# Decoder kernel on one core: a cross attention stage of its own with the sums inverted in 128 partitions, causal attention's pieces dealt over eight slots, key stores on SyncE and values' loads on GpSimd

### What is the reference?

```python
# layer 0, self-attention: 32 heads of 16, 8 key and value heads, rotary embedding, no mask
scores = jnp.einsum('bkgqd,bkld->bkgql', qg, k) * SCALE
attn = jax.nn.softmax(scores, axis=-1)
out = jnp.einsum('bkgql,bkld->bkgqd', attn, v)
# layer 0, cross attention: 8 heads of 64 rows; q = layer norm of x, k = v = context, all [B, 512, 512]
qk = jnp.einsum('bhdq,bhdl->bhql', qh, kh) * scale
sm = jax.nn.softmax(qk, axis=-1)
ret = gamma * jnp.einsum('bhql,bhdl->bhdq', sm, vh)
# layer 1, self-attention: 16 heads of 32, 4 key and value heads, causal
scores = jnp.einsum('bqhgd,bkhd->bhgqk', qg, k) * scale
scores = jnp.where(causal, scores, -jnp.inf)
attn = jax.nn.softmax(scores, axis=-1)
y = jnp.einsum('bhgqk,bkhd->bqhgd', attn, v)
```

### What was edited?

- Cross attention gets a function of its own, `cross_phase`, with a pipeline of eight steps. The row of sums is sent by DMA into a tile of 128 partitions with 4 elements each, inverted there in one instruction, stored to memory, and loaded back as a broadcast over 64 partitions. GpSimd issues the store of the inverses, the loads of x, of the inverses and of the values, and the store of the result; SyncE issues the loads of queries and keys, the maxima and the sums. TensorE's program puts the second half of a unit's weighted sum into the next step.
- Causal attention takes the sixteen score pieces of the first pass in an order that mixes widths, two a slot over eight slots, and splits the weighted sum in eight pieces, values and sums apart, some in the next unit's step. The transposed maxima go to a buffer of the scores instead of that of the output.
- In both projections SyncE issues the stores of the keys, ScalarE those of the queries.
- In the first self-attention GpSimd issues the loads of the values, SyncE the rest.

The diff; tile and semaphore declarations, fills and counts that go with it are left out.

```diff
@@ -232,6 +232,13 @@
                     t, q = st.item(3), st.slot(3)
                     sp.wait_ge(qkv_ready, t + 1)
                     sp.dma_start(v_out[bass.ds(t * P, P), :], qkv[q][:, NQK:NALL]).then_inc(v_stored[q], 16)
+                if st.live(5):
+                    t, q = st.item(5), st.slot(5)
+                    sp.wait_ge(qT_lo_ready, t + 1)
+                    for n, part in enumerate(k_order):
+                        parts = (qT_hi if part == "h" else qT_lo)[q]
+                        k_t = kT_out[n].rearrange("b p t -> p b t")[:, bass.ds(t // NTB, 1), bass.ds(t % NTB * P, P)]
+                        sp.dma_start(k_t, parts[:, KD:KD + 1, :].bitcast(F32)).then_inc(stored[q], 16)
...
@@ -316,11 +323,10 @@
                 if st.live(5):
                     t, q = st.item(5), st.slot(5)
                     act.wait_ge(qT_lo_ready, t + 1)
-                    for out, order, c0, c1 in ((qT_out, q_order, 0, KD), (kT_out, k_order, KD, KD + 1)):
-                        for n, part in enumerate(order):
-                            src = (qT_hi if part == "h" else qT_lo)[q]
-                            out_t = out[n].rearrange("b (c p) t -> p b c t", p=P)[:, bass.ds(t // NTB, 1), :, bass.ds(t % NTB * P, P)]
-                            act.dma_start(out_t, src[:, c0:c1, :].bitcast(F32).rearrange("p c (b t) -> p b c t", b=1)).then_inc(stored[q], 16)
+                    for n, part in enumerate(q_order):
+                        parts = (qT_hi if part == "h" else qT_lo)[q]
+                        q_t = qT_out[n].rearrange("b (c p) t -> p b c t", p=P)[:, bass.ds(t // NTB, 1), :, bass.ds(t % NTB * P, P)]
+                        act.dma_start(q_t, parts[:, 0:KD, :].bitcast(F32).rearrange("p c (b t) -> p b c t", b=1)).then_inc(stored[q], 16)
...
@@ -871,9 +877,6 @@
                             queries = qT[:, batch, bass.ds(head * HD, HD), :].rearrange("n b d t -> n d (b t)")
                             sp.dma_start(q_st[p][64 * r:64 * r + ROWS, hp, :].bitcast(F32), queries).then_inc(loaded[p], 16)
                         sp.dma_start(k_st[p][64 * r:64 * r + ROWS, :].bitcast(F32), keys).then_inc(loaded[p], 16)
-                    if st.reused(0):
-                        sp.wait_ge(pv_done, KC * (t - NS) + KC)
-                    sp.dma_start(v[p][:, :, 0:HD], v_dram[bass.ds(t // KVH * S, S), bass.ds(kv * HD, HD)].rearrange("(c p) d -> p c d", p=P)).then_inc(v_in[p], 16)
                 if st.live(2):
                     t, p = st.item(2), st.slot(2)
                     sp.wait_ge(max_ready, t + 1)
@@ -889,6 +892,11 @@
             pool.memset(ones[:, :], 1.0).then_inc(ones_set, 1)
 
             def step(st):
+                if st.live(0):
+                    t, p = st.item(0), st.slot(0)
+                    if st.reused(0):
+                        pool.wait_ge(pv_done, KC * (t - NS) + KC)
+                    pool.dma_start(v[p][:, :, 0:HD], v_dram[bass.ds(t // KVH * S, S), bass.ds(t % KVH * HD, HD)].rearrange("(c p) d -> p c d", p=P)).then_inc(v_in[p], 16)
                 if st.turn is None and st.base < B:
                     run_side_job(pool, st.base)
                 if st.live(4):
@@ -1025,6 +1033,254 @@
+def cross_phase(nc, name, xn_split, ctx_split, ctx_slices, x_in, x_out, inv_dram, ident_dram, gamma_dram):
...
+        DEPTH = 7
+        BANK = (0, 1, 2, 0)
+        N_FILLED = NS * (2 + 1 + 1)
+
+        @block.sync
+        def _(sp):
+            sp.dma_start(ident[:, :], ident_dram).then_inc(consts_in, 16)
+            sp.dma_start(gamma[:, :], gamma_dram).then_inc(consts_in, 16)
+
+            def step(st):
+                if st.live(0):
+                    t, p = st.item(0), st.slot(0)
+                    if st.reused(0):
+                        sp.wait_ge(st_ready, 2 * (t - NS) + 2)
+                    rows = bass.ds(t * HD, HD)
+                    sp.dma_start(q_hi[p][0:HD, :].bitcast(F32), xn_hi[rows, :]).then_inc(loaded[p], 16)
+                    sp.dma_start(k_hi[p][0:HD, :].bitcast(F32), ctx_hi[rows, :]).then_inc(loaded[p], 16)
+                    sp.dma_start(q_hi[p][HD:P, :].bitcast(F32), xn_lo[rows, :]).then_inc(loaded[p], 16)
+                    sp.dma_start(k_hi[p][HD:P, :].bitcast(F32), ctx_hi[rows, :]).then_inc(loaded[p], 16)
+                    sp.dma_start(q_lo[p][0:HD, :].bitcast(F32), xn_hi[rows, :]).then_inc(loaded[p], 16)
+                    sp.dma_start(k_lo[p][0:HD, :].bitcast(F32), ctx_lo[rows, :]).then_inc(loaded[p], 16)
+                if st.live(2):
+                    t, p = st.item(2), st.slot(2)
+                    sp.wait_ge(max_ready, t + 1)
+                    for row, src in ((TOP - 2, max_hi), (TOP - 1, max_lo)):
+                        sp.dma_start(q_lo[p][row:row + 1, :].bitcast(F32).rearrange("o (c t) -> o c t", t=P),
+                                     src[p][:, :].bitcast(F32)).then_inc(max_in[p], 16)
+                if st.live(4):
+                    t, p = st.item(4), st.slot(4)
+                    sp.wait_ge(o_copied, t + 1)
+                    sp.dma_start(total[p][:, :], o_sb[p][HD:HD + 1, :]).then_inc(total_in[p], 16)
+            pipeline(sp, units, DEPTH, step, NS)
+
+        @block.gpsimd
+        def _(pool):
+            pool.memset(ones[:, :], 1.0).then_inc(ones_set, 1)
+
+            def step(st):
+                if st.live(5):
+                    t, p = st.item(5), st.slot(5)
+                    pool.wait_ge(inverted, t + 1)
+                    pool.dma_start(inv_dram[bass.ds(t, 1), :].rearrange("o (p c) -> (o p) c", c=KC), inverse[p][:, :]).then_inc(inv_stored[p], 16)
+                if st.live(6):
+                    t, p = st.item(6), st.slot(6)
+                    pool.wait_ge(inv_stored[p], 16 * st.uses(6))
+                    pool.dma_start(x_t[p][:, :], x_in[bass.ds(t * HD, HD), :]).then_inc(inv_in[p], 16)
+                    pool.dma_start(inv[p][:, :], inv_dram[bass.ds(t, 1), :].to_broadcast([HD, S])).then_inc(inv_in[p], 16)
+                if st.live(0):
+                    t, p = st.item(0), st.slot(0)
+                    if st.reused(0):
+                        pool.wait_ge(pv_done, 2 * (t - NS) + 2)
+                    pool.dma_start(v[p][:, :, 0:HD], ctx_slices[bass.ds(t, 1), :, :, :].rearrange("u p c d -> p (u c) d")).then_inc(v_in[p], 16)
+                if st.live(7):
+                    t, p = st.item(7), st.slot(7)
+                    pool.wait_ge(out_ready, t + 1)
+                    pool.dma_start(x_out[bass.ds(t * HD, HD), :], out_t[p][:, :]).then_inc(stored[p], 16)
+            unrolled(pool, units, DEPTH, step, NS)
...
+        @block.scalar
+        def _(act):
...
+            def step(st):
+                for g in range(2):
+                    if g == 1 and st.live(4):
+                        t, p = st.item(4), st.slot(4)
+                        act.wait_ge(pv_done, 2 * (t + 1))
+                        if st.reused(4):
+                            act.wait_ge(out_ready, t - NS + 1)
+                        act.activation(o_sb[p][:, :], o_ps[:, :], ACT.Copy).then_inc(o_copied, 1)
+                    if st.live(3):
+                        t, b = st.item(3), 2 * st.slot(3, 2) + g
+                        act.wait_ge(st_ready, 2 * t + g + 1)
+                        if st.reused(3, 2):
+                            act.wait_ge(pv_done, 2 * (t - 2) + g + 1)
+                        act.activation(probs[b][:, :, :], st_ps[g][:, :, :], ACT.Exp, scale=scale).then_inc(exp_ready, 1)
+            pipeline(act, units, DEPTH, step, NS)
+
+        @block.tensor
+        def _(pe):
+            pe.wait_ge(consts_in, 32)
+            pe.wait_ge(filled, N_FILLED)
+
+            def pass_2(st, g):
+                t, p = st.item(3), st.slot(3)
+                if g == 0:
+                    pe.wait_ge(max_in[p], 32 * st.uses(3))
+                if not st.first(3):
+                    pe.wait_ge(exp_ready, 2 * t + g - 1)
+                for b in range(2):
+                    cols = slice((2 * g + b) * P, (2 * g + b + 1) * P)
+                    pe.matmul(st_ps[g][:, b, :], k_hi[p][:, cols], q_hi[p][:, :], start=True, stop=False)
+                    mm = pe.matmul(st_ps[g][:, b, :], k_lo[p][0:TOP, cols], q_lo[p][0:TOP, :], start=False, stop=True)
+                mm.then_inc(st_ready, 1)
+
+            def pass_1(st, qt):
+                t, p = st.item(1), st.slot(1)
+                if qt == 0:
+                    pe.wait_ge(loaded[p], 96 * st.uses(1))
+                if qt == 2 and st.live(2):
+                    pe.wait_ge(max_ready, st.item(2) + 1)
+                if qt == 3:
+                    pe.wait_ge(s1_read, KC * t + 1)
+                elif not st.first(1):
+                    pe.wait_ge(s1_read, KC * (t - 1) + (4, 2, 3)[qt])
+                cols = slice(qt * P, (qt + 1) * P)
+                pe.matmul(s1_ps[BANK[qt]][:, :], q_hi[p][:, cols], k_hi[p][:, :], start=True, stop=False)
```

(179 more changed lines are left out.)

72 lines of the change are left out of this document (66 added, 6 removed).

### Where does the old version spend its time?

How to read it: one execution, slowest core, us unless ns; L and a number is a source line. 1 busy time by engine, 2 the same in 40 slices (tenths; PEclk the granted TensorE clock), 3 DMA queues, 4 the chain that set the end, 5 groups by cost and what they waited for, 6 DMA issues and landing times. The chain is left out here.

```text
span 3006.9 us, 43828 instructions
## 1 busy us (share of the span) xinstructions
PE 2249.1 (75%) x12528; PEld 1622.2 (54%) x12528; DVE 1868.2 (62%) x3279; ACT 1223.0 (41%) x1732; POOL 1058.6 (35%) x945
## 2 busy tenths in 40 slices
PE   5748999965888641599989956499794941799899
PEld 4623333344555320588879945354373720688798
DVE  5447888745888766588843347655336553677544
ACT  2216777723222211587831113244431210688621
POOL 1133333331000044599941101122226034788711
PEclk9858999987999855799999977699997955899999
DMA  4453222155444343444323222443255140566433
GB/s 138 126 178 120 65 65 64 46 170 193 123 126 126 110 141 61 140 133 152 110 100 106 91 96 87 114 99 98 67 170 183 39 169 1 175 206 200 167 125 101
DMA packets 285983, 359.40 MB, mean 120 GB/s; under 512 B 87992, under 2 KB 169176, under 8 KB 282024
## 3 DMA queue, kind: packets, MB, share of 16 engines
q1 hardware_dynamic: 204712, 267.16, 28.4%
q0 software_dynamic: 27392, 64.55, 6.7%
q10 hardware_dynamic: 53760, 26.22, 2.9%
HBM read 360.83 MB, written 113.91 MB: 158 GB/s over the span
## 5 line engine op out<-in xcount | busy, mean ns | idle before, releaser
L1020 DVE TENSOR_REDUCE attn_neg_max<-attn_s_ps 128x1 f32<-128x512 f32 x512 | 323.3, 683 | 91.8 <-PE attn_s_ps L964 91.4
L927 ACT ACTIVATE attn_probs<-attn_st_ps 128x1024 f32<-128x1024 f32 x256 | 254.3, 1024 | 153.8 <-PE attn_st_ps L945 152.9
L964 PE MATMUL attn_s_ps<-attn_k_st,attn_q_st 48*128 48x512 f32 x512 | 204.4, 479 | 57.8 <-DMA attn_k_st<-kT_parts 35.9
L2512 DVE TENSOR_TENSOR ffn0experts_up_lo<-ffn0experts_up_raw,ffn0experts_up_hi 128x1408 fp32r<-128x1408 f32 x80 | 190.0, 2375 | 40.2 <-ACT ffn0experts_up_hi L2408 40.2
L964 PEld LDWEIGHTS attn_s_ps<-attn_k_st,attn_q_st 48*128 48x128 f32 x512 | 90.8, 196 | 223.6 <-DVE attn_neg_max L1020 172.8
L2512 DVE TENSOR_TENSOR ffn1experts_up_lo<-ffn1experts_up_raw,ffn1experts_up_hi 128x1024 fp32r<-128x1024 f32 x96 | 142.5, 1485 | 85.2 <-ACT ffn1experts_up_hi L2408 85.2
L2401 POOL TENSOR_TENSOR ffn0experts_dn_lo<-ffn0experts_dn_raw,ffn0experts_dn_hi 128x1536 fp32r<-128x1536 f32 x40 | 186.6, 4664 | 19.2 <-ACT ffn0experts_dn_hi L2441 17.3
L1249 DVE CUSTOM_DVE_ANT_0 attn_masked<-attn_s_ps,attn_mask 128x128 f32<-128x128 f32 (+3 forms) x256 | 115.6, 487 | 91.5 <-PE attn_s_ps L1185 89.0
L945 PE MATMUL attn_st_ps<-attn_q_st,attn_k_st 50*128 50x512 f32 x512 | 157.3, 456 | 7.1 <-DMA attn_q_st<-attn_max_lo 6.1
L400 POOL TENSOR_TENSOR qkv_q_cos<-qkv_qkv,qkv_cos 128x640 f32<-128x640 f32 x32 | 52.2, 1631 | 298.3 <-ACT qkv_qkv L347 298.3
L2401 POOL TENSOR_TENSOR ffn1experts_dn_lo<-ffn1experts_dn_raw,ffn1experts_dn_hi 128x1024 fp32r<-128x1024 f32 x48 | 135.9, 2832 | 33.9 <-ACT ffn1experts_dn_hi L2441 33.9
(11 more groups left out here) (507 smaller groups left out, 6885.8 us busy)
## 6 DMA issues: line engine op xcount, KB each, us to landing
ffn0experts_up_raw<-in_w_up SPq DMA_DIRECT2D x40, 1408.0 KB
ffn1experts_up_raw<-in_w_up SPq DMA_DIRECT2D x48, 1024.0 KB
ffn0experts_dn_raw<-in_w_down SPq DMA_DIRECT2D x40, 768.0 KB
ffn1experts_dn_raw<-in_w_down SPq DMA_DIRECT2D x48, 512.0 KB
qT_parts<-qkv_qT_hi ACTq DMA_DIRECT2D x48, 256.0 KB
attn_q_st<-qT_parts SPq DMA_DIRECT2D x128, 96.0 KB
attn_q_st<-qT_parts SPq DMA_DIRECT2D x48, 256.0 KB, 3.6
ffn_y<-ffn1experts_y SPq DMA_DIRECT2D x48, 256.0 KB, 3.4
```

Of the source, the lines that this page charges most:

```text
L927: act.activation(probs[g][:, :, :], st_ps[g % 2][:, :, :], ACT.Exp, scale=scale).then_inc(exp_ready, 1)
L964: pe.matmul(s1_ps[BANK[g]][:, :], q_st[p][half, hp, qt * P:(qt + 1) * P], k_st[p][half, :], start=True, stop=True).then_inc(s1_ready, 1)
L1020: dve.tensor_reduce(neg_max[p % 2][:, col:col + 1], s1_ps[BANK[g]][:, :], AX.X, ALU.max, negate=True).then_inc(s1_read, 1)
L2512: dve.tensor_tensor(lo[:, chunks, :], raw[:, chunks, :], hi[:, chunks, :].bitcast(F32), ALU.subtract).then_inc(up_lo_ready, 1)
```

### How fast was the old version?

| | |
|---|---|
| time, median of three | 3034.46 us (3031.86 to 3035.76) |
| the profiled execution | 3008.88 us, its span 3006.9 us, granted clock 0.873 |

### What happened to the run time?

New time over old: 0.9656, so faster.

The changed kernel takes 2931.99 us, the median of four runs (2919.61 to 2944.5), against 3035.11 us (3031.86 to 3044.1) for the kernel before. The ratio is 0.9656, with a 95% interval of 0.961 to 0.9702: 3.4% faster, about 103 us. The profiled executions stand 64 us apart, 3006.9 and 2943.0 us, since the one of before was a low one among its kind and the one of after the highest of its four.

The account below looks back on a forecast made before the run. The prediction took VectorE to fill cross attention's units, VectorE's maxima and TensorE to wait on each other in causal attention, and the rotation's chain to bound the projections: -46 - 37 - 2 = -85 us, so 2949 us, range 2922 to 2990.

Parts of the forecast that it names:

- TensorE's own work of 7.5 us then sets the unit, and 32 units give back 50 us: Cross attention: with VectorE no longer near its limit, TensorE's about 7.5 us sets each unit; 32 units give back 50 us.
- the 9.11 us: Cross attention before the change: the unit time the prediction started from, read from 894.51 to 903.62.
- Four reciprocals fill the unit: Cross attention before: VectorE fills the unit, four reciprocals of 0.93 us on 64x128 elements being 3.7 us of it.
- Fewer fills at the start, 2 us: Start of cross attention: fewer fills give back 2 us.
- 6 us more at the end of the stage: End of cross attention: two extra trips through memory, hidden elsewhere, add 6 us there.
- the term of 46 us: Cross attention as a whole: the predicted sum, -46 us.
- The key stores, 2 us: Projections: key stores take issue time off ScalarE, but the projection waits on the rotation's chain, so -2 us.
- Causal attention, 2.3 us of each unit, 37 us: Causal attention: mixed pieces over eight slots win 2.3 us of VectorE's 5.7 us idle a unit; 16 units, -37 us.
- The values' loads of the first self-attention, 0: First self-attention: values' loads on GpSimd change nothing, 0 us, as VectorE's maxima bound it.

### Why the prediction held, and where its steps were wrong

The prediction was 2949 us, 85 us faster, with a range of 2922 to 2990 us; the change took 2931.99 us, 103 us faster. The time lies in the range, but partly by luck: the key stores gave back some 35 us where 2 had been forecast, causal attention 12 us where 37 had been, and the two errors made up for each other.

**The main cause.** Cross attention is half of the gain: put alone into the kernel before, it shortened its stage by 48 us. In the kernel before, TensorE could not start a unit's scores until VectorE had done all its work of the step, and the new stage ends that. The timeline of the kernel before:

```profile
893.22 0.68 DVE L723 TENSOR_TENSOR cross_out_t<-cross_added,cross_x_t 64x512 f32<-64x512 f32 x1
...
894.13 0.28 DVE L735 TENSOR_TENSOR cross_max_lo<-cross_s_ps,cross_max_hi 4x128 fp32r<-4x128 f32 x1
...
895.26 0.69 DVE L743 TENSOR_REDUCE cross_neg_max<-cross_s_ps 128x1 f32<-128x512 f32 x1 [0.84 <-PE cross_s_ps L634]
...
896.20 0.69 DVE L743 TENSOR_REDUCE cross_neg_max<-cross_s_ps 128x1 f32<-128x512 f32 x1 [0.25 <-PE cross_s_ps L634]
...
896.92 1.76 DVE L712 RECIPROCAL cross_inv<-cross_o_sb 64x128 f32<-64x128 f32 x2
...
900.74 0.58 SPq L547 DMA_DIRECT2D cross_v<-in_ctx_slices  x1
...
903.24 0.28 DVE L735 TENSOR_TENSOR cross_max_lo<-cross_s_ps,cross_max_hi 4x128 fp32r<-4x128 f32 x1
```

VectorE finishes the transposed maxima at 894.41 us (894.13 + 0.28), and the next unit's first score matmul starts at 894.51. It finishes the next ones at 903.52, and the next first score matmul starts at 903.62. In 25 of the 31 units after the first it starts 0.10 us after the maxima. The code says why: the transposed maxima lie in the first buffer of scores, and `pass_1` waits for `max_ready` before it writes there. The profile puts the wait of 1.55 us ahead of this matmul down to the load of the values, but that load had landed: it was issued at 900.74, and these loads land 2.4 to 2.8 us after their issue, so by 903.54 at the latest. Only in six of the 31 units did the loads come last.

So a unit is one round. From the first score matmul (894.51) to VectorE's first reduction (895.26) it takes 0.75 us. From there to the maxima (903.52) VectorE works 8.0 us and idles 0.25; the four reciprocals are 3.5 us of it, from the start of each to the start of what follows. With the 0.10 us to the next matmul, the round is 9.1 us. About every fourth unit takes 9.9 us, so the mean of the stage is 9.35 us.

The change acts on this round twice. It puts the transposed maxima in the third buffer of scores, so the first score matmul no longer waits for them: in the kernel after it starts at 853.68 us, 0.88 us before the maxima are finished. And it takes the four reciprocals off VectorE. With the four reciprocals back on VectorE, all transfers back on SyncE, and only the new order, the deeper pipeline and the other buffer kept, the stage took 280.3 us, against 325.6 before and 274.4 with the whole change, and the kernel 2939.58 us. So without the cheaper inversion the new order is enough for 45.3 us. Moving the loads ahead of the maxima in SyncE's program isn't what does it: alone in the kernel before, that changed nothing (ratio 1.0006), although the loads then landed about 2 us before they were needed. Which other piece of the order counts was not tried; the timelines point to the buffer.

That the order is needed is not shown. The inversion in 128 partitions without the new order was not run. An estimate from the timeline above: the round without its reciprocals is 9.1 - 3.5 + 0.2 = 5.8 us, less than the 7.2 us that TensorE needs, so the inversion alone might have given back as much.

The stage's lengths also hide how the parts share the gain, as the end of the stage grew while its units shrank. All values are us:

| kernel | first score matmul to last weighted sum | mean unit | from there to the last store | to the next stage |
|---|---|---|---|---|
| before | 305.0 | 9.35 | 6.2 | 3.3 |
| new order, with four reciprocals and all transfers on SyncE | 254.0 | 7.68 | 12.9 | 3.4 |
| the whole change | 238.6 | 7.19 | 14.3 | 11.6 |

The order gives 51 us in the units and costs 7 us at the end; the inversion and the shared queues give another 15 us in the units and cost 10 us at the end, most of it in the pause after the last store. What is left of them, 5.9 us, is small against the 3 us by which such a stage varies, and the kernels' times can't tell the two apart (ratios 0.9658 and 0.9656).

**Point by point.**

- TensorE's own work of 7.5 us then sets the unit, and 32 units give back 50 us: right in kind, and too small. TensorE was busy 25.00 of 25.00 us at a granted clock of 1.00, against 0.93 to 1.00 before. But the 9.11 us were those of one short unit. By the means, 9.35 and 7.19 us, 31 units give back 67 us.
- Four reciprocals fill the unit: nearly. VectorE worked 8.0 of the unit's 9.1 us; it idled 31.8 us ahead of its reductions in the 260 us read, 1.1 us a unit, waiting for the scores that it had itself held up. What the step lacks is that hold. Where the hold is gone and the four reciprocals are back, VectorE has no idle time before its reductions and the unit takes 7.7 us, so there the cheap inversion is worth only 0.5 us a unit.
- Fewer fills at the start, 2 us: it was 1.1 us, from 11.0 to 9.9 us between the stage's first transfer and its first score matmul.
- 6 us more at the end of the stage, for two more trips through memory: too small, and mostly for other reasons. From the last weighted sum to the first transfer of the next stage it was 9.6 us before and 25.9 us after, 16 us more. With the new order alone it is 16.3 us, so the deeper pipeline costs 7 of them; 8 us are the longer pause after the last store, from 3.3 to 11.6 us; the trips through memory are left with 1 to 2 us. Ahead of the end, 66 us were won (305.0 to 238.6) where 52 had been reckoned with. So the term of 46 us came out at 51 us.
- The key stores, 2 us, as the projection waits on the rotation's chain: the step that failed most. The projections gave back 25.5 and 12.2 us, and with the key stores moved alone 22.1 and 12.5 us. The rotation's chain was the bound, but ScalarE's issues were taken to stand beside it. They lie on it, as the timeline of the kernel before shows:

```profile
128.98 0.39 ACTq L323 DMA_DIRECT2D qT_parts<-qkv_qT_hi  x1
...
130.82 0.99 ACTq L323 DMA_DIRECT2D kT_parts<-qkv_qT_hi  x2
...
132.02 0.34 ACTq L323 DMA_DIRECT2D kT_parts<-qkv_qT_lo  x1
...
132.46 0.71 ACT L329 ACTIVATE qkv_qT_hi<-qkv_qT_ps 128x640 fp32r<-128x640 f32 x1 [2.96 <-issue]
...
133.20 0.82 DVE L262 TENSOR_TENSOR qkv_qT_lo<-qkv_qT_ps,qkv_qT_hi 128x640 fp32r<-128x640 f32 x1 [6.73 <-ACT qkv_qT_hi L329]
...
136.79 0.82 DVE L286 TENSOR_TENSOR qkv_q_rot<-qkv_q_cos,qkv_q_sin 128x640 f32<-128x640 f32 x1
...
137.67 1.33 PE L367 MATMUL qkv_qT_ps<-qkv_ident,qkv_q_rot 128*128 128x128 f32 x5 [3.97 <-DVE qkv_q_rot L286]
```

  Six stores hold ScalarE for 3.4 us, its next copy of the transposed queries comes behind them, VectorE waits 6.73 us for that copy ahead of the rotation, and TensorE 3.97 us for the rotation. From ScalarE's copy of the projection (128.62) to the rotation (136.79) it took 8.2 us; in the kernel after the same way takes 5.9 us:

```profile
89.49 0.60 ACT L352 ACTIVATE qkv_qkv<-qkv_q_ps 128x512 f32<-128x512 f32 x1 [3.64 <-PE qkv_kv_ps L392]
...
92.15 0.70 ACT L335 ACTIVATE qkv_qT_hi<-qkv_qT_ps 128x640 fp32r<-128x640 f32 x1 [1.79 <-issue]
...
95.34 0.82 DVE L293 TENSOR_TENSOR qkv_q_rot<-qkv_q_cos,qkv_q_sin 128x640 f32<-128x640 f32 x1
```

  On top of it TensorE's gaps shrink, and its granted clock from 28 us to the end of the stage rises from 0.84 to 0.96; how the 25 us divide between the shorter chain and the clock was not measured. The Trainium skill, on its page "Trainium Kernel Development and Optimization", section Key Constraints, says that issuing from several engines only saves the sequencer's issue time. The runs agree, and show what that time can be worth: three issues a tile, 1.5 us (130.82 to 132.36), gave back 22 us over 16 tiles when they stood on a chain, the higher clock included.
- Causal attention, 2.3 us of each unit, 37 us: the term was three times too large. The unit lost 1.0 us, from 13.49 to 12.50, and the stage 12 us, in the change as alone. The overlap came about: TensorE's waits for the maxima fell from 16.0 us (8.3 ahead of score matmuls, 7.7 ahead of the transposes) to 4.3 us in the stage. But TensorE itself was next in line: in stretches at full clock it was busy 22.3 to 23.0 of 25 us before and is busy 24.5 of 25 us after. VectorE's idle time says nothing of how far off the next engine is. Cut into eight pieces the weighted sum even takes longer: in the timeline, each group of eight matmuls measured to the start of the next matmul, the eight groups take 5.3 us a unit after and 4.9 us before.
- The values' loads of the first self-attention, 0: right. With these loads alone on GpSimd the stage took 450.7 us against 451.2.

### What carries over to other kernels?

Before you act on a wait that the profile names, look at many units: if an instruction starts the same 0.10 us after another one in nearly all of them, that one holds it, whatever the profile names, and the semaphores in the code show through which buffer. A small operand that is parked in the buffer which the next unit needs first ties two engines into one round, and neither of them then looks full. Following an instruction until it comes again always adds up to the measured pace, so the sum proves nothing; that each hop starts without slack does. Where two parts of a change both shorten such a round, undoing one of them doesn't tell what the other was worth; read the units and the end of the stage apart. Count the issues on a compute engine's own queue as work of that engine when it stands in a chain. Before a gain is taken from one engine's idle time, add up what the next engine needs.

### What was not expected of the hardware?

- The pause between the last store of a stage and the start of the next was longer when GpSimd issued that store, and longer the more transfers its queue had carried. Behind cross attention it was 11.6 us with five transfers a unit on GpSimd (in the changed kernel and with that stage alone) and 7.1 us with three. With the last store on SyncE it was 3.3 us with none on GpSimd, and 3.4 us with two, the store and the load of the inverses. Behind the first self-attention it was 6.7 us before and 9.7 us with the values' loads on GpSimd too. Why was not tried.
- TensorE's granted clock fell in the middle of the first self-attention in some executions, whatever the code of that stage. In the kernel after it stood at 0.51 from 550 to 575 us, about the lower of its two levels (1.2 of 2.4 GHz), with TensorE busy 24.16 of 25.00 us (stretches below), and the stage took 475.4 us; the four other executions with the same code in it took 450.7 to 456.9 us. With the old code it fell to 0.50 in the same stretch once, and the stage took 465.3 us; in the execution of before it stayed at 1.00 there, and the stage took 451.2 us. What sets it off was not found.

```profile
500.00:525.00 25.00, 22.99 (x140) 8.66 (x135) 21.31 (x37) 17.32 (x19) 9.37 (x18) 1.00 0.21 64
525.00:550.00 25.00, 23.40 (x114) 8.69 (x110) 18.41 (x32) 15.11 (x16) 9.38 (x18) 0.73 0.20 60
550.00:575.00 25.00, 24.16 (x94) 8.68 (x86) 13.70 (x24) 10.89 (x13) 4.68 (x9) 0.51 0.10 31
```
